# Linear attention, feed-forward and gated experts on 8 cores: the query stage as a pipeline of single chunks, with the second norm's tokens turned by DMA

### Which function is being tuned?

```python
xn = layernorm(x)                                  # x: (4, 8192, 1024)
# s: attention block on xn
h = layer_norm(xn, norm1_g, norm1_b)
q, k, v = split(h @ qkv_w.T)                       # 16 heads of 64
q = elu(q) + 1;  k = elu(k) + 1
kv = einsum('bhnd,bhne->bhde', k, v)
ksum = sum(k, axis=2)
z = 1 / (einsum('bhnd,bhd->bhn', q, ksum) + 1e-6)
a = einsum('bhnd,bhde->bhne', q, kv) * z[..., None]
y = xn + a @ proj_w.T + proj_b
h = layer_norm(y, norm2_g, norm2_b)
s = y + gelu(h @ fc1_w.T + fc1_b) @ fc2_w.T + fc2_b
# g: 2 shared experts and the top 2 of 16 routed experts on xn
g = silu(shared(xn) + routed(xn))
out = x + s * g
```

### Which lines change?

The query stage runs as one loop over all 64 chunks n. In step n TensorE makes q of chunk n, the denominators of chunk n-2 and projection unit n-11. The denominators come from a block matrix of 128x128 for each chunk (`kdm`: ksum of a head, repeated over its 64 columns), so they lie in PSUM already spread over 128 rows; ScalarE inverts them there by Ln and Exp over 128x512 into `zB`, and GpSimd multiplies (`fnorm`, before on VectorE). q has three PSUM banks, the projection three. The residual `y1` goes to DRAM in fp32 (before: `y1` plus the fc2 bias in bf16, added by GpSimd); VectorE adds the fc2 bias in the feed-forward. The normed tokens `h2B` go to DRAM by tiles, and a DMA with transpose loads a group of them as `h2T`; VectorE puts gain and bias on it in place (`scale_h2`). The feed-forward takes the groups in order from 0. The transposes on TensorE, their eviction on ScalarE, the split and the spreading matmuls are gone.

```diff
+LAG = 11
...
     Z = region(0, 46)
-    fq = [Z.alloc(f"fq{i}", [128, NCH * 512], BF16) for i in range(2)]
-    fqn = Z.alloc("fqn", [128, NCH * 512], BF16)
+    fqn = [Z.alloc(f"fqn{i}", [128, NCH * 512], BF16) for i in range(2)]
+    fq = [Z.alloc(f"fq{i}", [128, 512], BF16) for i in range(4)]
     eB = [Z.alloc(f"eB{i}", [128, 512], BF16) for i in range(2)]
     emB = [Z.alloc(f"emB{i}", [128, 512], BF16) for i in range(2)]
-    zf = Z.alloc("zf", [16, 512], F32)
-    z2 = Z.alloc("z2", [48, 512], BF16)
+    zB = [Z.alloc(f"zB{i}", [128, 512], F32) for i in range(2)]
     pjb = Z.alloc("pjb_s", [128, D], F32)
-    f2b = Z.alloc("f2b_s", [128, D], F32)
...
     Z = region(102, 118)
+    xpB = [Z.alloc(f"xpB{i}", [128, D], F32) for i in range(2)]
     y1B = [Z.alloc(f"y1B{i}", [128, D], F32) for i in range(2)]
-    xpB = [Z.alloc(f"xpB{i}", [128, D], F32) for i in range(2)]
+    y1B.append(region(66, 70).alloc("y1B2", [128, D], F32))
...
+    yD = Z.alloc("yD", [128, D], F32)
+    shD = Z.alloc("shD", [128, D], BF16)
...
+        def load_h2(g):
+
+            if g:
+                e.wait_ge(d_f1, 32 * g)
+            else:
+                for k in range(2):
+                    e.wait_ge(r_yst[k], 16 * ((NJ + 1 - k) // 2))
+            for k in range(4):
+                e.wait_ge(b_hst[k], 16 * (g + 1))
+            e.dma_start(out=_t3(h2T.ap(), 512), in_=h2_dr[g * 512:(g + 1) * 512, :],
+                        transpose=True).then_inc(d_h2, 16)
+
         e.wait_ge(r_d, NJ)
         e.dma_start(out=pjb.ap(), in_=pjb_d).then_inc(s_bc, 16)
-        e.dma_start(out=f2b.ap(), in_=f2b_d).then_inc(s_bc, 16)
         load_xn(0)
         load_xn(1)
         for i in range(NO):
             if i + 2 < NO:
                 load_xn(i + 2)
-            e.wait_ge(b_yf, i + 1)
...
+            e.wait_ge(b_y1, 2 * (i + 1))
+            e.dma_start(out=tok_rows(y1_dr, i), in_=y1B[i % 3].ap()).then_inc(b_yst[i % 3], 16)
+            e.wait_ge(b_h2, i + 1)
+            e.dma_start(out=tok_rows(h2_dr, i), in_=h2B[i % 4].ap()).then_inc(b_hst[i % 4], 16)
+            if i == 7:
+                load_h2(0)
+
+        def load_x(n):
             if n >= 2:
                 e.wait_ge(d_out[n % 2], 16 * (n // 2))
-            else:
...
+            e.dma_start(out=xD[n % 2].ap(), in_=tok_rows(x_d, n)).then_inc(d_x[n % 2], 16)
+
+        def load_sh(n):
+            e.wait_ge(d_t, n)
+            e.dma_start(out=shD.ap(), in_=tok_rows(sh_dr, n)).then_inc(d_sh, 16)
+
+        def load_y(n):
+            e.wait_ge(d_s, n)
+            e.dma_start(out=yD.ap(), in_=tok_rows(y1_dr, n)).then_inc(d_y, 16)
+
+        e.wait_ge(b_xp, NO)
+        for k in range(3):
+            e.wait_ge(b_yst[k], 16 * ((NO + 2 - k) // 3))
+        e.dma_start(out=shD.ap(), in_=tok_rows(sh_dr, 0)).then_inc(d_sh, 16)
+        e.dma_start(out=f2b.ap(), in_=f2b_d).then_inc(s_f2b, 16)
+        e.dma_start(out=yD.ap(), in_=tok_rows(y1_dr, 0)).then_inc(d_y, 16)
+        load_x(0)
+        load_x(1)
         for n in range(NO):
+            if n + 1 < NO:
+                load_sh(n + 1)
             if n % 4 == 0 and n // 4 + 1 < NG:
                 load_h2(n // 4 + 1)
+            if n + 1 < NO:
+                load_y(n + 1)
             e.wait_ge(d_o, n + 1)
-            e.dma_start(out=tok_rows(out_d, sub_of(n)),
-                        in_=xD[n % 2].ap()).then_inc(d_out[n % 2], 16)
+            e.dma_start(out=tok_rows(out_d, n), in_=xD[n % 2].ap()).then_inc(d_out[n % 2], 16)
             if n + 2 < NO:
-                load_in(n + 2)
+                load_x(n + 2)
         e.wait_ge(d_out[0], 16 * (NO // 2))
...
-        def q_mm(g, o):
-            n = 8 * g + o
+        def q_mm(n):
+            g, o = n // 8, n % 8
             if o == 0:
                 t.wait_ge(c_h, 8 * (g + 1))
+            if n >= 3:
+                t.wait_ge(b_fq, n - 2)
+            mm8(pf(n % 3), lambda c: wq3[:, c, o * 128:(o + 1) * 128],
+                lambda c: xnT4[:, g, c, :]).then_inc(b_q, 1)
+
+        def den(n):
+
+            t.wait_ge(b_fq, n + 1)
             if n >= 2:
-                t.wait_ge(b_fq, n - 1)
...
+                t.wait_ge(b_z, n - 1)
+            t.matmul(pf(3 + n % 2), kdm.ap()[:, (n % 8) * 128:(n % 8 + 1) * 128], fq[n % 4].ap(),
+                     start=True, stop=True).then_inc(b_dn, 1)
+
+        def proj(n):
+            i, h = n // 2, n % 2
+            g, k = i // 4, i % 4
+            if n >= 3:
+                t.wait_ge(b_y1, n - 2)
+            for c in range(NCH):
+                if k == 0 and h == 0:
+                    t.wait_ge(b_fn, 8 * g + c + 1)
+                last = t.matmul(pf(5 + n % 3),
+                                _t3(fqn[g % 2].ap(), 512)[:, c, k * 128:(k + 1) * 128],
+                                kvp3[:, c, h * 512:(h + 1) * 512], start=c == 0, stop=c == NCH - 1)
+            last.then_inc(b_p, 1)
...
+        t.wait_ge(s_kd, 1)
+        for n in range(8 * NG + LAG):
+            if n < 8 * NG:
+                q_mm(n)
+            if 2 <= n < 8 * NG + 2:
+                den(n - 2)
+            if n >= LAG:
+                proj(n - LAG)
...
+            t.wait_ge(d_hs, g + 1)
...
         c_diag(0)
+        for hh in range(2):
+            rows = slice(hh * 64, hh * 64 + 64)
+            last = v.tensor_copy(_t3(kdm.ap(), 128)[rows, :, hh * 64:hh * 64 + 64],
+                                 ksum.ap()[rows, :].unsqueeze(2).broadcast_to([64, NCH, 64]))
+        last.then_inc(s_kd, 1)
...
-        def q_fin(g, o):
-            n = 8 * g + o
+        def q_fin(n):
+            o = n % 8
             v.wait_ge(b_e, n + 1)
-            own.then(v.tensor_scalar(emB[o % 2].ap(), eB[o % 2].ap(), 1.0, None, op0=ALU.min))
...
+            own.then(v.tensor_scalar(emB[n % 2].ap(), eB[n % 2].ap(), 1.0, None, op0=ALU.min))
+            if n >= 4:
+                v.wait_ge(b_fn, n - 3)
+            v.scalar_tensor_tensor(fq[n % 4].ap(), pf(n % 3), bq.ap()[:, 8 + o:9 + o],
+                                   emB[n % 2].ap(), op0=ALU.add, op1=ALU.max).then_inc(b_fq, 1)
+
+        def resid(n):
+            i, h = n // 2, n % 2
+            if h == 0:
+                v.wait_ge(b_xp, i + 1)
+                if i >= 3:
+                    v.wait_ge(b_yst[i % 3], 16 * (i // 3))
+                    v.wait_ge(b_h2, i - 2)
+            y1 = y1B[i % 3].ap()[:, h * 512:(h + 1) * 512]
+            v.wait_ge(b_p, n + 1)
+            v.tensor_tensor(y1, xpB[i % 2].ap()[:, h * 512:(h + 1) * 512], pf(5 + n % 3),
+                            op=ALU.add).then_inc(b_y1, 1)
+            v.wait_ge(b_y1, n + 1)
+            st = stB.ap()[:, (i % 2) * 12:(i % 2) * 12 + 12]
+            mv = mvB.ap()[:, (i % 2) * 2:(i % 2) * 2 + 2]
+            if h == 0 and i >= 2:
+                v.wait_ge(b_mv, i - 1)
+            last = v.bn_stats(st[:, h * 6:(h + 1) * 6], y1)
+            own.mark(last)
+            if h:
+                own.wait()
+                if i >= 2:
+                    v.wait_ge(b_h2, i - 1)
+                own.then(v.bn_aggr(mv, st))
+                v.tensor_scalar(nbB.ap()[:, i % 2:i % 2 + 1], mv[:, 0:1], -1.0, None,
+                                op0=ALU.mult).then_inc(b_mv, 1)
+
+        def scale_h2(g):
+            v.wait_ge(d_h2, 16 * (g + 1))
+            h3 = _t3(h2T.ap(), 512)
+            for c in range(NCH):
+                last = v.tensor_scalar(h3[:, c, :], h3[:, c, :], cc("g2", c), cc("b2", c),
+                                       op0=ALU.mult, op1=ALU.add)
+            last.then_inc(d_hs, 1)
 
         v.wait_ge(r_d, NJ)
-        own.then(v.memset(z2.ap(), 0.0))
...
+        for n in range(8 * NG + LAG):
+            if n < 8 * NG:
+                q_fin(n)
+            if n >= LAG:
+                resid(n - LAG)
+            if n == 8 * NG:
+                scale_h2(0)
+
+        v.wait_ge(s_f2b, 16)
+        for k in range(4):
+            v.wait_ge(b_hst[k], 16 * NG)
         for n in range(NO):
-            i = sub_of(n)
-            v.wait_ge(d_in[n % 2], 48 * (n // 2 + 1))
+            v.wait_ge(d_sh, 16 * (n + 1))
             v.wait_ge(d_yg, 32 * (n + 1))
             if n:
                 v.wait_ge(d_o, n)
-            own.then(v.scalar_tensor_tensor(tD.ap(), ygD[0].ap(), w12.ap()[:, i:i + 1],
-                                            shD[n % 2].ap(), op0=ALU.mult, op1=ALU.add))
-            v.scalar_tensor_tensor(tD.ap(), ygD[1].ap(), w12.ap()[:, 32 + i:33 + i], tD.ap(),
+            own.then(v.scalar_tensor_tensor(tD.ap(), ygD[0].ap(), w12.ap()[:, n:n + 1],
+                                            shD.ap(), op0=ALU.mult, op1=ALU.add))
+            v.scalar_tensor_tensor(tD.ap(), ygD[1].ap(), w12.ap()[:, 32 + n:33 + n], tD.ap(),
                                    op0=ALU.mult, op1=ALU.add).then_inc(d_t, 1)
+            v.wait_ge(d_y, 16 * (n + 1))
+            own.mark(v.tensor_tensor(yD.ap(), yD.ap(), f2b.ap(), op=ALU.add))
             v.wait_ge(d_t, n + 1)
```

(126 more changed lines are left out.)

144 lines of the change are left out of this document (16 added, 128 removed).

### What does the profiler show before the change?

The page is one execution under the profiler, slowest core; times in us unless marked ns, Lnnn a source line. Parts: engine busy times, 40 slices in busy tenths (PEclk is TensorE's granted clock), DMA queues, the critical chain, the costliest instruction groups (busy, mean ns, idle before and its releaser), DMA issues.

```text
span 2576.8 us, 36398 instructions; the slowest of 8 cores (2538.4 to 2576.8 us)
## 1 busy us (share of the span) xinstructions
PE 2364.2 (92%) x12359; PEld 1105.4 (43%) x12359; DVE 1049.1 (41%) x1735; ACT 857.6 (33%) x1455; POOL 460.6 (18%) x394
## 2 busy tenths in 40 slices
PE   4999898998899989998869888789999999999998
PEld 1555444554344444444423333344444444444444
DVE  3556467884223323222236666604042231413214
ACT  1555444552122223322225656541312213122130
POOL 0000000001323332333223434411010110101000
PEclk9999999998789999999989999899999999999999
DMA  9799855824967787878882434463131231313212
GB/s 165 130 172 176 140 99 107 156 67 138 249 226 258 266 278 249 287 239 280 214 187 70 111 88 110 111 139 123 41 131 58 90 106 59 131 37 111 82 66 82
DMA packets 97843, 375.42 MB, mean 146 GB/s; under 512 B 11968, under 2 KB 11968, under 8 KB 83968
## 3 DMA queue, kind: packets, MB, share of 16 engines
q0 software_dynamic: 37472, 218.42, 35.8%
q1 hardware_dynamic: 60192, 154.67, 18.2%
HBM read 359.71 MB, written 95.16 MB: 177 GB/s over the span
## 4 chain that ended last, share of the span: by engine, by line
PE 77%; DMA 9%; DVE 5%; issue 4%; ACT 3%; POOL 2%; DVEq 0%; SPq 0%; ACTq 0%; POOLq 0%
PE ps L716 17%; PE ps L731 17%; PE ps L431 17%; PE ps L419 11%; DMA xsR<-xn_dr,tidS 6%; PE ps L553 4%; PE ps L424 3%; PE ps L597 2%; PE ps L522 2%; ACT h2T L1302 1%; DMA h_dr<-h2T 1%; DMA wk_b<-wkT 1%; PE ps L457 1%; PE ps L695 1%; DMA wq_b<-wqT 1%
## 5 line engine op out<-in xcount | busy, mean ns | idle before, releaser
L716 PE MATMUL ps<-h2T,xnT 128*128 128x512 bf16 x2048 | 444.8, 380 | 3.3 <-ACT h2T L1302 3.3
L731 PE MATMUL ps<-fc2q,gel 128*128 128x512 bf16 x2048 | 443.3, 379 | 0.0
L716 PEld LDWEIGHTS ps<-h2T,xnT 128*128 128x128 bf16 x2048 | 200.8, 98 | 245.9 <-issue 5.3
L731 PEld LDWEIGHTS ps<-fc2q,gel 128*128 128x128 bf16 x2048 | 200.4, 98 | 241.6
L1355 ACT ACTIVATE gel<-ps,cf_s 128x512 bf16<-128x512 f32 x256 | 175.8, 687 | 310.5 <-PE ps L716 310.5
L1479 POOL DMA_INDIRECT ygD<-ys_dr,posi x64 | 70.6, 1104 | 803.3 <-DVE tD L1155 791.0
L1159 DVE SCALAR_TENSOR_TENSOR tD<-sD,tD 128x1024 f32<-128x1024 f32 x32 | 39.2, 1225 | 410.2 <-ACT sD L1360 410.2
L553 PE MATMUL ps<-wt,xsT 128*128 128x512 bf16 x632 | 161.2, 401 | 0.0
L419 PE MATMUL ps<-xnT,wq_b 128*128 128x512 bf16 x512 | 130.4, 405 | 27.9 <-DVE fq L1083 23.0
L1249 ACT ACTIVATE sgR<-ps 128x256 bf16<-128x256 f32 x79 | 30.3, 384 | 371.4 <-PE ps L553 371.4
L1389 POOL DMA_INDIRECT wt<-wt_dr,widx x79 | 74.1, 938 | 439.7 <-PE ps L522 423.6
(11 more groups left out here) (185 smaller groups left out, 2948.1 us busy)
## 6 DMA issues: line engine op xcount, KB each, us to landing
xA<-x SPq DMA_DIRECT2D x64, 512.0 KB, 7.1
wt_dr<-wr POOLq DMA_DIRECT2D x16, 1536.0 KB, 20.0
ys_dr<-ysR SPq DMA_DIRECT2D x79, 256.0 KB
xD<-x SPq DMA_DIRECT2D x32, 512.0 KB, 5.9
out<-xD SPq DMA_DIRECT2D x32, 512.0 KB, 2.8
xn_dr<-xtok SPq DMA_DIRECT2D x32, 256.0 KB, 9.3
sh_dr<-shC SPq DMA_DIRECT2D x32, 256.0 KB, 6.2
xnB<-xn_dr SPq DMA_DIRECT2D x32, 256.0 KB, 3.7
```

Of the source, the lines that this page charges most:

```text
L716: last = t.matmul(pf(o % 4), fc13[:, c, o * 128:(o + 1) * 128], _t3(h2T.ap(), 512)[:, c, :], start=c == 0, stop=c == NCH - 1)
L731: last = t.matmul(pf(bank + h), gel.ap()[:, o * 512 + k * 128: o * 512 + (k + 1) * 128], fc2q[o // 8].ap()[:, (o % 8) * 1024 + h * 512: (o ...
```

### What were the times without the change?

| What | Value |
|---|---|
| median of the timed runs | 2560.34 us |
| profiled execution, its own time | 2578.39 us |
| span of the profile (core 7, the slowest) | 2576.8 us |
| spans of the eight cores | 2538.4 to 2576.8 us |
| mean granted TensorE clock | 0.960 (core 7) to 0.974 |
| PE busy over the span | 2364.2 us (92%) |
| DVE, ACT, POOL busy | 1049.1, 857.6, 460.6 us |
| fc1 matmuls, 2,048 | 444.8 us |
| load of one group of `h2T`, 1,024 KB, issue to landing | 4.9 us |

### What happened to the run time?

The kernel now needs 3.7% less time.

The kernel after takes 2461.5 us (executions of 2458.4, 2461.5 and 2482.0 us) against 2561.0 us before (median of 4). The ratio is 0.9626 with a 95% interval of 0.9587 to 0.9665, which makes it 3.7% faster, about 96 us. A fourth execution of the kernel after took 2712.9 us, with the cores of one die slower at a lower granted clock (with it the median is 2471.7 us), and such executions are left out of every time and ratio here. The profiled execution took 2458.4 us, with spans of 2432.7 to 2456.9 us.

A forecast was written before the change was run, and what follows sets the result against it. PE was expected to bound the query stage, at about 250 us instead of 361, with the feed-forward staying dense on PE: 2560.3 - 111 + 4 = 2453 us, range 2436 to 2492.

The forecast's parts named there:

- the one behind the last projection: End of the query stage: the drain goes, since fc1 can start behind the last projection; no separate size given.
- PE sets the pace at 3.7 us a step: Query stage: PE needs 3.7 us per step, against estimates of DVE 2.8, ACT 3.1 and GpSimd 2.3.
- Lags of 2 and 11 steps cover the chains: Query stage: with lags of 2 and 11 steps the chains are covered, so PE should set the pace.
- The first eleven steps run at ScalarE's pace and add 3 to 5 us: Start of the query stage: eleven steps without a projection run at ScalarE's pace, adding 3 to 5 us.
- The stage takes 250 us instead of 361: Query stage: about 250 us instead of 361, 111 us less, with 236 us of matmuls on TensorE.
- The 10 us for late buffers and clock dips: Query stage: late buffers, GpSimd and clock dips may add 10 us.
- 4 us for the transposed load and late weights in the feed-forward: Feed-forward: a transpose under 50 us costs nothing within each 55 us fc2 stretch; 4 us allowed, also for late weights.
- A transposed load of 75 us would overrun each fc2 stretch: Feed-forward, strongest way to the other side: seven fc2 stretches overrun by 24 us each, giving 2621 us; slower 0.04.

### Why was the prediction right, and where its sizes were off?

**The main cause.** The change makes the kernel 3.7% faster because in the query stage TensorE, which sets its pace, has less work and hardly ever stands any more: the stage's median length over the cores falls from 356.4 to 251.9 us. TensorE's work falls by 34.6 us of that: 20.7 us of transposes, and 64 matmuls of 0.2165 us, since the denominators now come out spread over 128 rows. The other 70 us were time in which TensorE stood or ran slowly. 15 us of them lay between the last projection and fc1. The largest single piece of the rest is a stop at each change from one group of 512 tokens to the next: six or seven waits of more than 1 us on each core, 20.5 us together as a median of the cores, and some 4 us more behind them at the lower clock. The other 30 us are smaller pieces. TensorE's waits in the stage on core 7, the slowest of the kernel before, show them (what waited, for what: us in total, times, longest us):

```profile
PE ps L419 <- DVE fq L1083: 25.2, 12, 3.7
PE ps L424 <- ACT h2T L1302: 17.6, 13, 4.4
PE ps L663 <- DVE z L1092: 5.4, 2, 4.9
PE ps L663 <- DVE fqn L1102: 5.3, 17, 0.5
```

The first row is mostly the stop. The second is transposes that wait for ScalarE's evictions, the last two are spreading matmuls that wait for VectorE; the longest of both stand in the last group. TensorE's clock was at half for 54 of this core's 361 us, and for 14 of 250 us on the slowest core of the kernel after, where the only waits left are 9.0 us for the last residual inputs.

One stop on core 7 of the kernel before (start us, us, engine, line, operation; in brackets the idle time and what ended it):

```profile
1465.65 2.88 ACT L1302 ACTIVATE h2T<-ps,cf_s 128x128 bf16<-128x128 bf16 x8
...
1466.00 3.63 PE L419 MATMUL ps<-xnT,wq_b 128*128 128x512 bf16 x16
...
1468.39 0.66 ACT L1328 ACTIVATE zf<-ps,cf_s 16x512 f32<-16x512 f32 x1
1469.15 0.63 ACT L1329 ACTIVATE zf<-zf 16x512 f32<-16x512 f32 x1
...
1469.68 0.66 ACT L1294 ACTIVATE eB<-ps,bq 128x512 bf16<-128x512 f32 x1
...
1470.33 2.13 POOL L1448 TENSOR_TENSOR xpB<-xnB,pjb_s 128x1024 f32<-128x1024 bf16 x1
...
1470.45 2.16 DVE L1079 TENSOR_SCALAR emB<-eB 128x512 bf16<-128x512 bf16 x1 [3.31 <-ACT eB L1294]
...
1472.85 0.75 DVE L1083 SCALAR_TENSOR_TENSOR fq<-ps,bq,emB 128x512 bf16<-128x512 f32 x1 [0.24 <-DVE emB L1079]
...
1473.75 3.57 PE L419 MATMUL ps<-xnT,wq_b 128*128 128x512 bf16 x8 [3.67 <-DVE fq L1083]
```

TensorE has made two chunks of q into its two banks and can't go on. ScalarE comes from eight evictions (2.88 us), inverts the denominators of the whole group (`zf`, 1.3 us), and only then takes the exponential of q; VectorE's minimum (`emB`) takes 2.16 us beside GpSimd's add, where it takes 0.29 us without it, its maximum (`fq`) 0.75, and TensorE has waited 3.67 us. Two chunks of q are 3.46 us of work, and the chain behind the first of them is longer. By these rows about 1.9 us of the 3.67 are GpSimd's add; this is an estimate, as no run moved that add. The wait can cost more than itself, as the clock is lower behind it, seen in the column before the last two:

```profile
1466.00:1469.50 3.50, 3.50 (x18) 1.60 (x18) 0.80 (x3) 3.41 (x10) 3.50 (x2) 1.00 0.48 152
1473.80:1477.20 3.40, 3.40 (x8) 0.96 (x8) 1.85 (x4) 0.77 (x3) 0.00 (x0) 0.50 0.81 149
```

The granted clock is 1.00 ahead of the wait and 0.50 behind it, 1.2 GHz instead of 2.4, and the next 8 matmuls take 3.57 us instead of 1.90. Behind five of the six waits of core 7 the clock was low, and behind two of six on core 5. The Trainium skill, "TensorE: Matmul & The Clock Gate", section "Part 1: The HAM clock gate", ties the engine's two clocks to how busy it has been. The trace agrees here, with 3.67 us of idle time in front of the 0.50, but a wait of 3.56 us at 1559 us of the same core had no slow stretch behind it.

What removed the stop was narrowed by runs. Taking the transposes and evictions out of the kernel before gave 20.5 us, 7.7 of them behind the last projection, and left the stop (335.9 us, waits of up to 3.2 us): ScalarE was then in time, but VectorE still stood at the residual and statistics of the last tile. A third buffer for the residual inputs in the kernel before gave 2.0 us. With all parts of the change in blocks of 8 chunks and 8 projections, hence in an order by groups, the stage took 253.8 us once the residual inputs had enough buffers, and no wait for q was longer than 1.6 us on its slowest core. So it is not the interleaving that removed the stop, but the other parts of the change; this is by exclusion. These parts are the third q bank, the denominators and inversions chunk by chunk, the multiply moved from VectorE to GpSimd, the bias add taken off GpSimd, and the third banks and buffers of the projection and of `y1`. None of them was run apart from the others, so how much each is worth stays open. Nor did the prediction name the stops: it reached its 250 us from TensorE's work alone, and of the lost time before it named the one behind the last projection.

**"PE sets the pace at 3.7 us a step": right.** The next q follows 3.67 us later, and PE is busy 49.79 of 50 us. The estimates for the others were near: over 50 us VectorE is busy 37.8 us, which is 2.8 us a step (2.8 forecast), ScalarE 38.2 us or 2.8 (3.1), GpSimd 30.9 us or 2.3 (2.3).

**"Lags of 2 and 11 steps cover the chains": right.** TensorE waits for neither chain in the kernel after. With the projection 9 chunks behind instead of 11, it waited 1.6 to 1.9 us a group and the stage took 262.2 us. A distance of 10 and other lags of the denominators than 2 were not tried.

**"The first eleven steps run at ScalarE's pace and add 3 to 5 us": not for this reason, and less.** The first projection starts after 24.8 us, with 106 matmuls in front of it, 22.9 us of work, so these steps add 1.9 us. TensorE doesn't wait for ScalarE in them: its first 23 matmuls take 6.98 us instead of 4.98 at the lower clock, which is the 2 us, and from 1310 to 1330 us it is busy 19.89 of 20 us at full clock.

**"The stage takes 250 us instead of 361": right after, too high before.** It takes 251.9 us, 16.3 more than the 235.6 us of work, where the prediction had 14: the 1.9 us above, 9.0 us of waits for late residual inputs, and some 5 us at the lower clock around them (granted clock 0.89 and 0.77 from 1525 to 1555 us). The 10 us for late buffers and clock dips were an allowance and not worked out, so that the total came so near is partly luck. But 361 us was the slowest core of one profile. The median of the cores is 356.4, so the gain is 104.5 us and not 111. This is the larger of the two sizes that were off. (The 36.48 us of busy TensorE read for the stage's last 50 us also hold 16 us of dense fc1 behind the stage: in its own last 34 us TensorE was busy about 20.6.)

**"4 us for the transposed load and late weights in the feed-forward": the size and the place were off.** The feed-forward takes 7.0 us more. The transposed loads cost it nothing, landing 6.0 us after issue as a median (4.9 us for the plain loads before) within the 55 us of fc2 matmuls that cover each. The wait is for ScalarE's first gelu eviction, 7.4 us on core 6: it may not overwrite its region before the last residual input is added, and the load of xn for it takes 14.6 us among 2 MB of fc2 weights. With that load of weights issued behind the last adds, the stages took 7.6 and 4.3 us less and the kernel 2452.9 us. Both misses have one sign: 6.5 us on the query stage and 3.0 us here, against the 8.5 us between 2453 us and the measured 2461.5 us.

**"A transposed load of 75 us would overrun each fc2 stretch": did not come up.** The longest seen took 22.4 us (24.9 us on another core), when the feed-forward began with the last group and its load ran beside those of the weights. The query stage was then 45 us longer, as fc1 had to wait for the last norm, its store and that load. So the order of the feed-forward is a condition of the gain. By the Trainium skill, "Advanced Engine Details and Errata", section "DMA Advanced Topics", transposing DMAs on TRN2 are as fast as plain ones. Here 1 MB took 6.0 us transposed and 4.9 us plain, and the measurement decides.

**What the interleaving is worth.** By itself 9 us: 253.8 us in blocks against 244.9 by turns, with the same buffers. With the change's own two buffers it is worth 54 us (306.3 against 251.9), because blocks ask for a tile's residual input every 3.5 us while they project, and turns every 7.3 us; the chain of load, add and norm kept up with the second rate and not with the first. The turn by DMA has a second role of the same kind: with the evictions' work put back on ScalarE the stage took 310.9 us, ScalarE being busy 47 of 50 us.

### What carries over to other kernels?

Look for the step that needs a whole group before anything may go on (here 16 rows of denominators and their inversion, though the runs did not weigh them apart from the other parts) and for the banks that should bridge it; at every such stop count the matmuls at half clock behind it too. Interleaving two streams unit by unit halves the rate at which each asks for inputs, and so it can stand in for buffers: give a blocked order the buffers before blaming the order. Where one stage hands over to the next, put small loads that the old stage still needs ahead of the big weight loads of the new one.

### What did the runs show of the hardware that was not expected?

VectorE's short bf16 operations can take as long as the GpSimd operation beside them. The minimum over `emB`, 128x512 in bf16, in the kernel after (min/median/max in ns), and two rows of the timeline:

```profile
L1076 DVE TENSOR_SCALAR emB<-eB x64: 283/386/2244, 1310.5 to 1521.7; 128x512 bf16<-128x512 bf16 x64
```

```profile
1403.90 2.14 POOL L1411 TENSOR_TENSOR xpB<-xnB,pjb_s 128x1024 f32<-128x1024 bf16 x1 [4.63 <-DMA xnB<-xn_dr]
1403.94 2.24 DVE L1076 TENSOR_SCALAR emB<-eB 128x512 bf16<-128x512 bf16 x1
```

It takes 0.28 us alone and 2.24 us when it starts just behind GpSimd's add of 2.14 us, and ends 0.14 us after it. Its mean was 442 ns before and is 622 ns after, where GpSimd has the multiply too. In the kernel before such a case sits inside each of the six stops of core 7 (1.2 to 2.2 us instead of 0.29). The Trainium skill, "SBUF — State Buffer", section "Who interferes with whom", says that VectorE in a two-port mode and GpSimd exclude each other for a whole instruction. These rows agree with it.

Loads of one size differed widely: `xnB`, 256 KB, took 2.6 to 14.6 us, median 4.4, and the transposed megabyte 6.0 to 24.9 us. For the first, moving the 2 MB load of weights behind them brought the longest on the slowest core down to 9.9 us.
